# Giving the first batch of an attention prologue its own written-out order

## What was changed

The prologue no longer follows the general list filtered for b = -1: VectorE and ScalarE have lists of their own for it. KTT is cleared by GpSimd (half 0) and VectorE (half 1) as their first work, and V's ones columns are set right after by GpSimd. The first weight is split in two pieces of two k-tiles each, among the `xt` steps; TensorE waits per k-tile. The fourth weight goes into the place of the first, once that is split; its high part is made in two pieces and its low part in four, in batch 0, at the places of the `at` and `o` steps which batch 0 has not. k's rotation of the prologue uses buffers RAK and RBK, laid over the probabilities PR. The three constant copies move behind the weights' high parts. The second batch's x is loaded right after the first, the other six after the fourth weight is split. The diff, cut to its core:

```diff
+        RAK = at("aRAK", [P, TPB, HH, HD], 148)
+        RBK = at("aRBK", [P, TPB, HH, HD], 150)
...
-        WRAW = [X[:, 4 * w + 4:4 * w + 8, :] for w in range(3)]
-        WRAW.append(V[:, :, :, :, :].rearrange("p a t h d -> p (a t h d)").rearrange("p (k n) -> p k n", k=KT))
+        WRAW = [X[:, 4 * w + 4:4 * w + 8, :] for w in (0, 1, 2, 0)]
...
+        VECTOR_PROLOGUE = steps("""
+            stats norm low.0.0.2 xt.0 low.0.2.4 xt.1 low.1.0.4 low.2.0.4 rope.1.0 rope.1.1 stack.1.0.0 stack.1.0.1
+            stack.1.1.0 stack.1.1.1 turn.1.1.0.0 turn.1.1.0.1 turn.1.1.1.0 turn.1.1.1.1
+            next-score.0 next-score.1 next-score.2 next-rope.0.0
+        """)
+        SCALAR_PROLOGUE = steps("""
+            high.0.0.2 xt.0 high.0.2.4 xt.1 high.1.0.4 high.2.0.4 const
+            stack.1.0.0 stack.1.0.1 turn.1.0.0.0 turn.1.0.0.1 turn.1.0.1.0 turn.1.0.1.1
+            stack.1.1.0 stack.1.1.1 turn.1.1.0.0 vals.1 turn.1.1.0.1 turn.1.1.1.0 turn.1.1.1.1
+            next-score.0 next-score.1 next-score.2
+        """)
+        HIGH_LATE = {("at", 0): (0, 2), ("at", 1): (2, 4)}
+        LOW_LATE = {("at", 0): (0, 1), ("o", 0): (1, 2), ("at", 1): (2, 3), ("o", 1): (3, 4)}
+
+        def rope_buffers(b, f, w):
+            return (RAK, RBK) if isinstance(b, int) and b == -1 and (f, w) == (1, 1) else (RA, RB)
+
...
                 else:
                     do(b, *step)
 
-        def run(eng, order, do, beside):
-
-            follow(do, -1, [s for s in order if ahead(s)])
-            follow(do, 0, [s for s in order if s[0] not in ("at", "o")])
+        def run(eng, order, do, beside, prologue=None, late=None):
+
+            follow(do, -1, prologue or [s for s in order if ahead(s)])
+            for step in order:
+                if step[0] not in ("at", "o"):
+                    follow(do, 0, [step])
+                elif late and step[:2] in late[1] and step[-1] == (1 if step[0] == "o" else step[1]):
+                    late[0](3, *late[1][step[:2]])
             with eng.Fori(1, B - 1) as i:
                 follow(do, i, order)
             for step in order:
...
...
-            for w in range(1, 4):
+            for w in range(1, 3):
                 sp.dma_start(WRAW[w], wqkvo[w]).then_inc(s_w[w], 16)
             sp.wait_ge(s_x, 16)
-            sp.wait_ge(s_wlo, 4)
-            with sp.Fori(1, B) as i:
+            sp.dma_start(X[:, TPB:2 * TPB, :], x_in[1]).then_inc(s_x, 16)
+            sp.wait_ge(s_wlo, KT)
+            sp.dma_start(WRAW[3], wqkvo[3]).then_inc(s_w[3], 16)
+            sp.wait_ge(s_x, 32)
+            sp.wait_ge(s_wlo, 4 * KT)
+            with sp.Fori(2, B) as i:
                 sp.dma_start(X[:, bass.ds(i * TPB, TPB), :],
                              x_in[bass.ds(i, 1)].rearrange("a p t n -> p (a t) n")).then_inc(s_x, 16)
...
         def gpsimd(pool, beside):
             nc.gpsimd.memset(half[:, :], -0.5).then_inc(s_half, 1)
+            nc.gpsimd.memset(KTT[:, 0, :, :, :].bitcast(U32), 0).then_inc(s_zero, 1)
+            nc.gpsimd.memset(V[:, :, :, :, HD:32], 1.0).then_inc(s_zero, 1)
...
-                    if isinstance(b, int) and b == -1:
-                        nc.gpsimd.memset(KTT[:, :, :, :, :].bitcast(U32), 0).then_inc(s_zero, 1)
...
-                    nc.gpsimd.tensor_tensor(RA[:, :, :, :], RA[:, :, :, :], RB[:, :, :, :], ALU.add).then_inc(s_rr, 1)
-                    if isinstance(b, int) and b == -1 and a == (1, 1):
-                        pool.wait_ge(s_wlo, 4)
-                        nc.gpsimd.memset(V[:, :, :, :, HD:32], 1.0).then_inc(s_zero, 1)
+                    ra, rb = rope_buffers(b, *a)
+                    nc.gpsimd.tensor_tensor(ra[:, :, :, :], ra[:, :, :, :], rb[:, :, :, :], ALU.add).then_inc(s_rr, 1)
...
-            act.wait_ge(s_cst, 48)
-            nc.scalar.copy(ident_r[:, :], ident[:, :]).then_inc(s_cd, 1)
-            nc.scalar.copy(identb[:, :], ident[:, :]).then_inc(s_cd, 1)
-            nc.scalar.copy(maskb[:, :], maskf[:, :]).then_inc(s_cd, 1)
-
-            def weight(w):
+            def high(w, k0, k1):
                 act.wait_ge(s_w[w], 16)
-                nc.scalar.copy(WH[:, w, :, :], WRAW[w]).then_inc(s_whi, 1)
-
-            weight(0)
+                nc.scalar.copy(WH[:, w, k0:k1, :], WRAW[w][:, k0:k1, :]).then_inc(s_whi, k1 - k0)
 
             def do(b, kind, *a):
-                if kind == "xt":
+                if kind == "high":
+                    high(*a)
+                elif kind == "const":
+                    act.wait_ge(s_cst, 48)
+                    nc.scalar.copy(ident_r[:, :], ident[:, :]).then_inc(s_cd, 1)
+                    nc.scalar.copy(identb[:, :], ident[:, :]).then_inc(s_cd, 1)
+                    nc.scalar.copy(maskb[:, :], maskf[:, :]).then_inc(s_cd, 1)
...
-                    if isinstance(b, int) and b == -1 and t == 1:
-                        for w in range(1, 4):
-                            weight(w)
...
+                        if isinstance(b, int) and b == -1 and (t, g) == (0, 0):
+                            act.wait_ge(s_zero, 3)
...
-                        act.wait_ge(s_zero, 2)
+                        act.wait_ge(s_zero, 3)
...
-                    if isinstance(b, int) and b == -1:
-                        split_weight(0)
...
-                    if isinstance(b, int) and b == -1 and t == 1:
-                        split_weight(1)
...
+                    if isinstance(b, int) and b == -1 and w == 0:
+                        dve.wait_ge(s_cst, 48)
...
-                    b4 = RB[:, :, :, :].rearrange("p t h (k e) -> p t h k e", e=2)
-                    if not (isinstance(b, int) and b == -1 and w == 0):
+                    ra, rb = rope_buffers(b, f, w)
+                    b4 = rb[:, :, :, :].rearrange("p t h (k e) -> p t h k e", e=2)
+                    if not (isinstance(b, int) and b == -1):
 
                         dve.wait_ge(s_lo, b * 8 + (4 * f + 2 * w + 4))
-                    nc.vector.tensor_tensor(RA[:, :, :, :], bank[:, :].rearrange("p (t h d) -> p t h d", t=TPB, h=HH),
+                    nc.vector.tensor_tensor(ra[:, :, :, :], bank[:, :].rearrange("p (t h d) -> p t h d", t=TPB, h=HH),
...
-                    if isinstance(b, int) and b == -1:
-                        split_weight(2 + w)
...
-            def split_weight(w):
-                dve.wait_ge(s_whi, w + 1)
-                nc.vector.tensor_tensor(WL[:, w, :, :], WRAW[w], WH[:, w, :, :].bitcast(F32),
-                                        ALU.subtract).then_inc(s_wlo, 1)
-
-            run(dve, VECTOR_STEPS, do, beside)
+            def low(w, k0, k1):
+                dve.wait_ge(s_whi, KT * w + k1)
+                nc.vector.tensor_tensor(WL[:, w, k0:k1, :], WRAW[w][:, k0:k1, :], WH[:, w, k0:k1, :].bitcast(F32),
+                                        ALU.subtract).then_inc(s_wlo, k1 - k0)
+
+            run(dve, VECTOR_STEPS, do, beside, VECTOR_PROLOGUE, (low, LOW_LATE))
...
-            pe.wait_ge(s_cd, 3)
...
-                        if first:
-                            pe.wait_ge(s_wlo, w + 1)
...
+                        if first and t == 0:
+                            pe.wait_ge(s_wlo, KT * w + k + 1)
...
+                    if first and (w, t, g) == (0, 0, 0):
+                        pe.wait_ge(s_cd, 3)
...
+                    if isinstance(b, int) and (b, u) == (0, 7):
+                        pe.wait_ge(s_wlo, 4 * KT)
```

More of the change, by code:

```diff
@@ L274, in do @@
                     nc.gpsimd.tensor_tensor(rstd[:, :], ve[:, :], half[:, :], ALU.pow).then_inc(s_pow, 1)
-                    if isinstance(b, int) and b == -1:
-                        nc.gpsimd.memset(KTT[:, :, :, :, :].bitcast(U32), 0).then_inc(s_zero, 1)
                 elif kind == "rope":
                     fr_wait_read(pool, b, ("proj", *a))
-                    nc.gpsimd.tensor_tensor(RA[:, :, :, :], RA[:, :, :, :], RB[:, :, :, :], ALU.add).then_inc(s_rr, 1)
-                    if isinstance(b, int) and b == -1 and a == (1, 1):
-                        pool.wait_ge(s_wlo, 4)
-                        nc.gpsimd.memset(V[:, :, :, :, HD:32], 1.0).then_inc(s_zero, 1)
+                    ra, rb = rope_buffers(b, *a)
+                    nc.gpsimd.tensor_tensor(ra[:, :, :, :], ra[:, :, :, :], rb[:, :, :, :], ALU.add).then_inc(s_rr, 1)
             run(pool, GPSIMD_STEPS, do, beside)
         def scalar(act, beside):
-            act.wait_ge(s_cst, 48)
-            nc.scalar.copy(ident_r[:, :], ident[:, :]).then_inc(s_cd, 1)
-            nc.scalar.copy(identb[:, :], ident[:, :]).then_inc(s_cd, 1)
-            nc.scalar.copy(maskb[:, :], maskf[:, :]).then_inc(s_cd, 1)
-            def weight(w):
+            def high(w, k0, k1):
                 act.wait_ge(s_w[w], 16)
-                nc.scalar.copy(WH[:, w, :, :], WRAW[w]).then_inc(s_whi, 1)
-            weight(0)
+                nc.scalar.copy(WH[:, w, k0:k1, :], WRAW[w][:, k0:k1, :]).then_inc(s_whi, k1 - k0)
             def do(b, kind, *a):
-                if kind == "xt":
```

(16 more changed lines are left out.)

## What the kernel has to compute

```
x = L0_attn_x                                  # 8 x 256 x 512
x = x + attn(layernorm(x), wq, wk, wv, wo)     # 32 heads of 16, causal
x = x + ffn(layernorm(x), int4 gate, up, down)
x = x + L1_attn(layernorm(x), ...)
x = x + routed(layernorm(x), ...)

def attn(x, wq, wk, wv, wo):
    q, k, v = x @ wq, x @ wk, x @ wv           # each to b x s x 32 x 16
    q, k = rotary(q), rotary(k)
    p = softmax(where(causal, q @ k.T / sqrt(16), lowest))
    return (p @ v) @ wo
```

## Baseline

| | |
|---|---|
| median of 3 runs | 1395.42 us (1394.63 to 1396.33) |
| the profiled execution: time, span | 1396.56 us, 1394.8 us |
| TensorE, VectorE, ScalarE, GpSimd busy, share of the span | 95%, 65%, 53%, 26% |
| mean granted TensorE clock, share of full speed | 0.993 |
| chain that ended last, by engine | PE 81%, DVE 11%, ACT 3%, issue 2%, POOL 1% |
| `norm` of one 128 x 512 tile (L377), x16: shortest, median, longest | 0.528, 0.541, 7.117 us |
| remainder of one weight (L468, 128 x 2048), the first | 2.28 us |
| adding the halves of a rotation (L280) at 46.48 us, in batch 0 | 1.27 us |
| x of the first batch issued, landed | 0.75, 4.3 us |

### Profiler output for the unedited kernel

The page is one execution under the profiler, slowest core; times in us unless marked ns, Lnnn a source line. Parts: engine busy times, 40 slices in busy tenths (PEclk is TensorE's granted clock), DMA queues, the critical chain, the costliest instruction groups (busy, mean ns, idle before and its releaser), DMA issues.

```text
span 1394.8 us, 22295 instructions
## 1 busy us (share of the span) xinstructions
PE 1330.2 (95%) x8176; PEld 1105.2 (79%) x8176; DVE 902.1 (65%) x1641; ACT 745.5 (53%) x1512; POOL 359.2 (26%) x262
## 2 busy tenths in 40 slices
PE   4999999999999978999999999999999999999997
PEld 3788888888888856788788787787888888888885
DVE  6888887888888897766766877767523232223445
ACT  4776676777668687655656766642221121213332
POOL 4010100001010104666666776611120020110000
PEclk9999999999999999999999999999999999999998
DMA  3300000000000013100300310010010020000001
GB/s 143 106 1 2 1 0 0 0 0 0 0 0 0 1 48 109 44 1 5 117 0 23 108 46 1 16 46 23 23 46 1 1 68 0 23 1 0 31 31 61
DMA packets 15496, 39.24 MB, mean 28 GB/s; under 512 B 2241, under 2 KB 2625, under 8 KB 14913
## 3 DMA queue, kind: packets, MB, share of 16 engines
q1 hardware_dynamic: 15424, 38.30, 8.3%
HBM read 34.10 MB, written 4.19 MB: 27 GB/s over the span
## 4 chain that ended last, share of the span: by engine, by line
PE 81%; DVE 11%; ACT 3%; issue 2%; POOL 1%; DMA 0%; DVEq 0%; POOLq 0%; ACTq 0%
PE PB L63 17%; PE PB L65 17%; PE PB L64 17%; PE PB L1450 6%; PE PB L1452 6%; PE PB L550 5%; PE PB L513 3%; PE PB L565 2%; PE PB L538 2%; DVE tT L1091 1%; DVE X L1108 1%; PE PB L1322 1%; DVE taKTT L423 1%; DVE anmx L431 1%; PE PB L1411 1%
## 5 line engine op out<-in xcount | busy, mean ns | idle before, releaser
L1091 DVE SCALAR_TENSOR_TENSOR tT<-PB,tsgu,tT 128x512 f32<-128x512 f32 x224 | 157.7, 745 | 101.1 <-PE PB L1452 93.5
L814 POOL TENSOR_TENSOR tT<-tT 128x512 f32<-128x512 f32 x112 | 171.0, 1527 | 141.8 <-DVE tT L1091 141.8
L903 ACT ACTIVATE tT<-PB,tsgu 128x512 f32<-128x512 f32 x224 | 141.8, 685 | 114.6 <-PE PB L1452 108.0
L341 ACT ACTIVATE taPR<-PB,anmx 128x128 f32<-128x128 f32 (+1 forms) x512 | 174.0, 428 | 35.7 <-DVE anmx L431 33.3
L1450 PE MATMUL PB<-tXTH,tQ 128*128 128x512 f32 x448 | 177.5, 396 | 9.9 <-DVE tT L1091 7.6
L1452 PE MATMUL PB<-tXTL,tQ 128*128 128x512 f32 x448 | 174.9, 391 | 0.0
L280 POOL TENSOR_TENSOR taRA<-taRA,taRB 128x512 f32<-128x512 f32 x32 | 44.9, 1404 | 390.9 <-DVE taRB L406 390.9
L1286 DVE TENSOR_TENSOR tHF<-PB,tSG 128x512 f32<-128x512 f32 x40 | 27.7, 692 | 180.8 <-PE PB L65 180.8
L431 DVE TENSOR_REDUCE anmx<-PB 128x2 f32<-128x512 f32 (+1 forms) x192 | 128.3, 684 | 16.3 <-PE PB L533 9.0
L63 PE MATMUL PB<-tXTH,tGUH 128*128 128x512 f32 x320 | 125.4, 392 | 0.0
L65 PE MATMUL PB<-tXTH,tGUL 128*128 128x512 f32 x320 | 124.7, 390 | 0.0
(11 more groups left out here) (171 smaller groups left out, 3185.7 us busy)
## 6 DMA issues: line engine op xcount, KB each, us to landing
tRGI<-in_gu SPq DMA_DIRECT2D x14, 512.0 KB, 4.7
tRG<-in_gu SPq DMA_DIRECT2D x10, 512.0 KB, 3.5
X<-in_x SPq DMA_DIRECT2D x8, 512.0 KB, 3.4
out<-X SPq DMA_DIRECT2D x8, 512.0 KB, 2.8
tRDI<-in_d SPq DMA_DIRECT2D x14, 256.0 KB, 2.8
tSC<-in_sd SPq DMA_DIRECT2D x14, 256.0 KB, 4.0
X<-in_wqkvo SPq DMA_DIRECT2D x3, 1024.0 KB, 7.4
tRD<-in_d SPq DMA_DIRECT2D x10, 256.0 KB, 3.3
```

Source lines behind the costliest of these rows:

```text
L341: ins = nc.scalar.activation(PR[:, j, h * w:(h + 1) * w], SC[j][:, h * w:(h + 1) * w], ACT.Exp, bias=nmx[:, j, h:h + 1])
L814: nc.gpsimd.tensor_tensor(t[:, 0, :], t[:, 0, :], t[:, 1, :], ALU.add).then_inc(self.s_sum, 1)
L903: nc.scalar.activation(self.T[:, m % 4, p, :], PB[k][:, :], ACT.Identity, scale=self.sgu[:, c:c + 1]).then_inc(self.s_ta, 1)
L1091: nc.vector.scalar_tensor_tensor(t, PB[k][:, :], self.sgu[:, c:c + 1], t, ALU.mult, ALU.add).then_inc(self.s_tv, 1)
```

## A guess before measuring

The prediction took TensorE's wait for its first operands as the bound, the prologue's length entering the time almost one to one. 1395.4 − 9 (both steps together) + 0.5 given back in batch 0 gave 1387 us, range 1383.5 to 1391.5.

## Timing with the edit

The edit hardly moved the run time (-0.42%).

| | before | after |
|---|---|---|
| median of 6 runs each | 1395.06 us (1394.28 to 1396.33) | 1389.49 us (1387.82 to 1390.16) |
| ratio, 95% interval | | 0.9958 [0.9946, 0.9971] |
| span of the profiled execution | 1394.8 us | 1388.4 us |
| first projection matmul | 17.73 us | 11.48 us |
| first score matmul (timeline) | 42.23 us | 35.42 us |

The kernel became 5.6 us faster. The timeline of the changed kernel from the start to the first projection: start, duration, engine, line, operation. It answers to the earlier trace rows.

What follows compares the result with a forecast made beforehand.

Steps and rivals of the forecast that it cites:

- first step: Prologue up to the first projection: early, shared KTT clearing and the first weight in halves save 6 us.
- The feared way to the slower side: Clearings delay normalising to 12 us or later, fourth weight's pieces stall batch 0; near 1399 us, slower 0.03.
- Second step: First projection to first score: quicker addition of q's rotation and own buffers for k's rotation save 2.5 to 3 us more.
- Third step: Batch 0: the fourth weight's copies (1.9 us, ScalarE) and remainders (2.3 us, VectorE) give back 0.5 us.

Runs made afterwards that it cites:

- the six altered kernels: Changed kernel with late clearing, fourth weight in prologue, shared rotation buffers, or v's remainder moved (two places, no ratio); kernel before with early clearing. Ratios 0.9948 to 1.0005.
- the version whose load came 0.18 us earlier: Changed kernel with k's rotation in the shared buffers again, made behind q's stacking; ratio to the kernel before 0.9968 [0.9957, 0.998].

## Review

### Why the forecast held its range, and where two of its steps missed

The forecast was 1387 us, in a range of 1383.5 to 1391.5; 1389.49 was measured, 5.6 us faster instead of 8.4. The mechanism of its first step was right. Two terms of its sum were mis-sized, both to the hopeful side, and the range was wide enough to hold that.

**The main cause.** The time comes from clearing KTT, the buffer of the turned keys whose unused halves must be zero, before x has landed. In the kernel before, GpSimd's clearing (6.92 us) began as VectorE began to normalise x, and the two normalisations took 7.57 us. Cleared early they take 1.00 us. With nothing but this put into the kernel before, the time was 0.9965 [0.9951, 0.9979] of it and a mark in the trace, the layer norm's reciprocal root for the fourth batch, came 4.19 us earlier; the whole change brings 4.75 us there. The two ratios overlap (0.9958 [0.9946, 0.9971] for the whole change), so it is the marks that tell them apart. With this alone taken out of the changed kernel the gain was gone (1.0005 [0.9996, 1.0015]), and the same mark came 6.5 us later. The 4.19 and the 6.5 us differ by 2.3 us, so the rest of the change is worth more when x is ready early. Part of that is seen at the start of the first projection: the rest of the change, with the first weight in pieces, takes 1.63 us off it with early clearing (13.11 to 11.48) and 0.76 us with late clearing (17.73 to 16.97). What remains between them was not taken apart. Nor was clearing early on one engine alone.

The Trainium skill has a rule for this in "SBUF — State Buffer", section "Who interferes with whom": VectorE and GpSimd share one pair of ports as an exclusive lock, and an instruction that needs it (on VectorE a `tensor_scalar` in its two-port mode) waits until the other has finished. By that rule the normalisation waits out the clearing, and the trace agrees: the first of them took 7.117 us and ended at 14.33, just behind the clearing's end at 14.05; the shortest took 0.528 us. That this instruction ran in its two-port mode is taken from the rule; no row names the mode.

**First step, right.** The forecast had normalising end near 8.5 us and the first projection start near 11.5. Measured were 8.89 and 11.48: normalising ended 0.4 us late, and the way from there to the projection was 0.4 us shorter than the forecast's 3, so the exact hit on the projection is luck. The feared way to the slower side, that the two clearings hold each other up, did not come: side by side each half took 3.5 us, half of the 6.92 us of the whole. The later one ended at 5.14, so the statistics began 0.7 us after x had landed (in the kernel before at once, at 4.32), which is why normalising ended late.

**Second step, mis-sized.** A quicker addition of q's rotated halves and buffers of its own for k's rotation were to bring 2.5 to 3 us more by the first score. (The forecast put that score at 42.39 us, from the view of the chain that ended last; the timeline has 42.23, which is used here.) The lead grew from 6.25 us at the first projection to 6.81 at the first score, by 0.56 us. Stage by stage, before against after:

| from, to | before | after | difference |
|---|---|---|---|
| first projection, q's rotation | 4.77 | 6.51 | +1.74 |
| q's rotation, q's addition | 1.44 | 1.43 | −0.01 |
| q's addition, q's stacking | 3.27 | 1.31 | −1.96 |
| q's stacking, first turning of q | 1.40 | 1.91 | +0.51 |
| first turning of q, of k | 6.77 | 5.61 | −1.16 |
| first turning of k, first score | 6.85 | 7.17 | +0.32 |

Both savings came, 1.96 and 1.16 us. The forecast left out what pays for them, 2.6 us in the other rows. The new order has VectorE make the remainders (the low parts) of k's and v's weights (4.50 us) ahead of q's rotation, which therefore starts 1.74 us later behind the projection. The quick addition is the other side of that. When v's remainder ran beside the addition, q's rotation started 1.65 us earlier but the addition took 3.25 us, and the first score came 0.24 us later. When it was put behind q's stacking instead, TensorE waited 1.1 us for it in v's projection, and the first score came 1.91 us later, 1.2 us of them through one more stretch at the lower clock. So neither of these two other places gains anything; others were not tried. The 0.51 us ahead of q's turning come from k's own buffers: k's addition on GpSimd now runs beside q's two stack subtractions on VectorE, which take 1.76 us instead of 1.29, and with the buffers shared again the turning began 0.48 us earlier. The last 0.32 us lie in the matmuls of v's projection: from k's first turning to the last of them it is 1.75 us before (35.38 to 37.13), all at a granted clock of 1.00, and 2.07 us in the changed kernel (28.25 to 30.32), where the clock is 0.50 until about 29.2 us.

With the rotation buffers shared again the first score came 0.91 us later, so own buffers are worth 0.9 us, all told. It is not because the sum of k's halves is ready sooner, since ScalarE has no time for it before 25.87 us. It is because k's rotation empties the accumulator bank that TensorE needs for turning q: with shared buffers it waited 1.60 us for it.

**Third step, mis-sized.** The fourth weight's copies and remainders in batch 0 were put at 0.5 us, since the steps left out there would leave room. They cost 1.9 to 2.0 us. VectorE was busy 29.71 of 31.60 us from the first score on, 1.75 us more than before, TensorE 1.6 us less (28.98 against 30.59), and the lead shrank from 6.8 to 4.8 us. With both parts of that weight's splitting put into gaps of the prologue, TensorE was busy 30.58 us again and the fourth batch's mark came 1.93 us earlier. TensorE's waits in the changed kernel name VectorE for 1.6 us of it. The size was off as well: one of the four pieces fell beside GpSimd's addition and took 1.39 us instead of 0.68, so the four took 3.44 us together where the forecast counted 2.3. The row that the forecast had in its hand (15.46 of 17.60 us busy) already was the batch without the left-out steps. Their room had been counted twice.

**The sum.** 6.8 us at the first score less 2.0 us in batch 0 leaves 4.8 us near the end of attention; the forecast had 9 less 0.5. The medians differ by 5.6 us, the spans of the two profiles by 6.4. The rest of that lies behind, in layers whose code is unchanged. The largest piece, 1.15 us, is between the marks at 509.71 and 560.26 us of the kernel before, which lie 50.55 us apart: the changed kernel's profile shows 49.40, while the six altered kernels show 50.47 to 50.86. What makes it is not shown. As none of them shares it, a difference from run to run is likely, and the ratio's interval is wide enough to hold it. These 0.8 us of the medians helped the forecast; they owe nothing to its reasoning.

### What to carry to other kernels

Housekeeping such as clearing belongs in the time in which the first load is on its way, and shared between two engines it was done in 3.5 us instead of 6.9; look at what VectorE does while GpSimd works, since an instruction many times its usual length points at a collision. When a work is moved into a stage that left some steps out, the busy time of that very stage decides what it costs: with VectorE 88% busy, 3.4 us of work in four pieces cost 2 us. In a prologue follow every weight's remainder both ways, to what it delays on its own engine and to the matmul that needs it, and ask which accumulator bank a step sets free besides the data that it makes.

### What the runs showed of the hardware

- GpSimd's addition of two 128x512 tiles took 3.24 to 3.25 us when VectorE's subtraction of two tiles in SBUF (2.28 us) ran beside it, and 1.27 us without it, in the same kernel. The extra 1.98 us are most of the subtraction's length, and the subtraction kept its 2.28 us. VectorE is the one that pays in the other order: its two stack subtractions took 1.76 us beside GpSimd's addition for k, 1.29 us without it, and one piece of a remainder in batch 0 took 1.39 us beside an addition that had begun 0.43 us earlier, 0.68 us without. The same section of the Trainium skill's "SBUF — State Buffer" says that VectorE with two inputs in SBUF collides with a GpSimd instruction that reads SBUF, and that the first to start holds the lock; these rows agree.
- A clearing on VectorE and one on GpSimd did not wait for each other (3.47 and 3.51 us for 4096 elements each, overlapping from 1.67 to 4.44 us); GpSimd alone took 6.92 us for 8192. No row has VectorE clearing alone. The same section says that a VectorE instruction with at most one SBUF input outside its two-port modes doesn't contend, and the trace agrees.
- ScalarE's table load (1.28 us) stood at 0.74 us in the kernel before. In the changed kernel it comes at 7.11, behind the first weight's landing, so the first copy starts at 8.40, and VectorE waits 0.66 us for it before the first remainder (9.55). In the version whose load came 0.18 us earlier (6.93) the first projection also started 0.17 us earlier (11.31). What an early load would give was not tried.
- In every version TensorE's granted clock fell to 0.50 (1.2 GHz) between 0.9 us ahead of its first turning of q and 1.8 us behind it, with an idle time of 2.1 to 4.0 us just before that turning, and came back to 1.00 (2.4 GHz) while it projected v. The change moved this stretch but did not remove it; only the version with v's remainder behind q's stacking had a second one ahead of the first score. At the start of the first projection the profile gives 1.00, yet the matmuls follow each other at 0.21 us, as they do at 0.50, for the first 3.6 us in the kernel before and 4.0 us in the changed one, and then at 0.12 us: there the spacing tells more than the clock's column.
